# One-core early-fusion block: value product ahead of the scores and in two halves of the heads, bias rows out of the transposes, row scaling and routing weights on GpSimd, another order of work on the engines

## The chip, the cores and the metric

The kernel runs on one core of one Trainium2 chip, as one launch. The time is that of the device for the whole program, in microseconds; the median of the timed runs counts. Five engines work in their own order of instructions and wait for one another by semaphores: TensorE (PE in the rows, its weight loads PEld), VectorE (DVE), ScalarE (ACT), GpSimd (POOL) and SyncE (SP), which issues most DMAs.

## The reference

Patches of 32 images are projected to 192 channels, 32 text rows follow 16 patch rows of each image (48 tokens each, 1,536 in all), then causal attention with 12 heads of 16 and a mixture of 8 experts with the best 2 for each token and a capacity of 480 rows per expert.

```python
h = patches(x) @ W + b + pos_emb              # (32, 16, 192)
h = concat([h, txt], axis=1)                  # (32, 48, 192)
X = layernorm(h)
q, k, v = rope(X @ Wq + bq), rope(X @ Wk + bk), X @ Wv + bv
weights = softmax(where(causal, q @ k.T / 4, -inf))   # per head
h = h + (weights @ v) @ Wo + bo
Y = layernorm(h)
top_p, top_i = top_k(softmax(Y @ gate_w.T), 2); w = top_p / sum(top_p)
# each expert takes its tokens in order, up to 480
z = rms_scaled(2 * Y) * norm_w[e]
y = Y + (silu(z @ w13g[e].T) * (z @ w13u[e].T)) @ w2[e].T
h = h + sum over the two experts of w * y
```

## The kernel before

Tokens lie in 12 tiles of 128 rows (t), which are also 16 pairs of images (j, 96 tokens). Everything is written in raw instructions: each engine has its own list, the order of which is the order of its Python code, and each wait is written out as a semaphore count.

The first 30 us load inputs, make the patch tokens and bring the first tiles to q and k. Then comes a loop over j = 0 to 17, on all engines at once. In the list of TensorE block j does, in this order: `values(j-2)` (probabilities times v), `scores(j)` (mask and q k), `v_product(j-1)`, `turn_probs(j-1)` (transposes of the probabilities), then for some j `qk_product(t)`, `turn_attention(j-2)`, for some j `turn_qk(t)` (transposes of k and q), `project(t)` (output projection and gate logits), `turn_x(t)` (transposes of a normalised tile) and `positions(b)` (ranks of the tokens within the experts). Five dictionaries at the head of the file say for which j these run: MULTIPLIED, X_TURNED, TURNED, PROJECTED and ROUTED. All waits between pairs hold because the banks are few: the scores have one bank pair (`sc[0]`), transposes of probabilities, q and k share `sc[1]`, v and the turned x share `b5`, the values and the ranks share `b6`, and the turned attention and the projection share `b7`.

VectorE does in block j: `divide(j-2)` (softmax denominator), `shift(j)` (maximum and subtraction), `norm2` of the tile before last, `route` in blocks 7, 11 and 15, `residual(t)` of the tile that was projected one block earlier (h, logits, statistics, the two largest logits), `statistics` and `deviation`, `norm1`, `rotate` (rope), `assign` (slots and routing weights). ScalarE does `copy_v`, `copy_probs`, `copy_attention`, `exponent`, `copy_q`, `copy_k`, `copy_x`. It copies v in four instructions of 48 x 96 because the two images lie on different partitions of `v_o`. GpSimd adds the rope parts (`rotated`), raises variances to powers (`rstd`, `power2`), and issues the indirect DMAs that write each token's row to its two slots in HBM (`scatter(t)`, two issues). A row has 192 normalised channels, 8 weights, the token's number, the deviation's inverse and the RMS factor.

After the loop the last tiles are routed (batches 3 and 4), GpSimd writes their slots, and TensorE runs idle matmuls (`stay_warm`, L371, 34 and then 20 of them). When all slots are written, SyncE loads the rows of each expert, and eight experts follow, each with about 14.7 us of matmuls back to back; indirect DMAs add the results to the output.

The ones row that carries the biases is a row of its own in `xT1` and `oT1` (row 64), written once.

Of the kernel before, what the change touches and what calls it, by code (L numbers as in the profile page):

```python
# [11 lines left out]
ALU = mybir.AluOpType  # L12
# [28 lines left out]
ROW = D + E + 3  # L41
W_COL, ID_COL, RSTD_COL, RMS_COL = D, D + E, D + E + 1, D + E + 2
# [6 lines left out]
VCOLS = np.concatenate([np.arange(h * HD, (h + 1) * HD) for h in ORDER])  # L49

# [7 lines left out]
SCATTERED = {8: (0,), 9: (1,), 10: (2,), 12: (3,), 13: (4,), 14: (5,), 16: (6,), 17: (7,), 18: (9, 10, 11)}  # L58
# [3 lines left out]
IDS0 = POW0 + 3  # L62
# [4 lines left out]
def shape_constants():  # L67
# [18 lines left out]
    power = np.full((P, 3), -0.5, np.float32)  # L86
# [18 lines left out]
def build(nc, patches, hinit, posb, tokb, tokw, wqkg, wv, wo, wot, gate, w13, w2, normw,  # L105
          rope, mask, small, order, ident, out):
    slots = nc.dram_tensor("slots", (E * CAP, ROW), F32, kind="Internal").ap()
    with ExitStack() as ctx:
# [59 lines left out]
        ve1 = sb("ve1", [P, NT])  # L168
        rstd1 = sb("rstd1", [P, NT])
        std1 = sb("std1", [P, NT])  # L170
        xn = sb("xn", [P, 2, 2 * P])
        xT0 = sb("xT0", [P, 2, GTOK])
        xT1 = sb("xT1", [D1 + 1, 2, GTOK])
# [12 lines left out]
        oT0 = sb("oT0", [P, 2, GTOK])  # L186
        oT1 = sb("oT1", [D1 + 1, 2, GTOK])
        st2 = sb("st2", [P, 6])
        mv2 = sb("mv2", [P, 2])
        vp = sb("vp", [P, 2, 2])  # L190
        iv = sb("iv", [P, 1])
# [85 lines left out]
        s_gap = sem("logit_gap"); s_ratio = sem("ratio_ready"); s_slot = sem("slot_ready")  # L277
# [14 lines left out]
        def _(sp):  # L292
# [56 lines left out]
            def residual(lo, hi):  # L349
                sp.wait_ge(s_row, hi)  # L350
                sp.dma_start(ho[:, lo:hi, :], h_all[:, lo:hi, :]).then_inc(s_h_out, 16)
# [16 lines left out]
        def _(pe):  # L368
# [18 lines left out]
            def qk_product(t):  # L387
                pe.wait_ge(s_xT, t + 1)
                if t >= 1:
                    pe.wait_ge(s_rot, t)  # L390
                g, lo = (t // GT) % 2, (t % GT) * P
                pe.matmul(qk_o, xT0[:, g, lo:lo + P], wqkg0_sb[:, :], start=True, stop=False)  # L392
                pe.matmul(qk_o, xT1[:, g, lo:lo + P], wqkg1_sb[:, :], start=False, stop=True).then_inc(s_qkp, 1)  # L393
# [56 lines left out]
            def values(j):  # L450
                pe.wait_ge(s_pT, 2 * (j + 1))
                pe.wait_ge(s_v, 4 * (j + 1))
# [20 lines left out]
            def project(t):  # L473
# [6 lines left out]
                pe.matmul(proj_o, oT0[:, g, lo:lo + P], wo0_sb[:, :], start=True, stop=False)  # L480
                pe.matmul(proj_o, oT1[:, g, lo:lo + P], wo1_sb[:, :], start=False, stop=True).then_inc(s_proj, 1)
# [47 lines left out]
            for j in range(NPAIR + 2):  # L529
                if j >= 2:  # L530
                    values(j - 2)
                if j < NPAIR:
                    scores(j)
                if 1 <= j <= NPAIR:
# [3 lines left out]
                    v_product(j - 1)  # L538
                    pe.wait_ge(s_qT, max(t + 1 for i, t in TURNED.items() if i < j))
# [30 lines left out]
                if j in X_TURNED:  # L570
                    pe.wait_ge(s_v, 4 * j)
                    turn_x(X_TURNED[j])
# [81 lines left out]
        def _(act):  # L654
# [30 lines left out]
            def copy_v(j):  # L685
# [3 lines left out]
                for two in range(2):  # L689
                    for odd in range(2):  # L690
                        row, lo = two * HALF, odd * HALF
                        act.copy(vbd[lo:lo + S, j % 2, two, :, odd, 0:HD],  # L692
                                 v_o[row:row + S, :].rearrange("p (a b d) -> p a b d", b=2, d=HD)[:, :, odd, :]).then_inc(s_v, 1)
# [16 lines left out]
            def copy_attention(j):  # L710
                g, lo = (j // GP) % 2, (j % GP) * 2 * S
                act.wait_ge(s_ot, j + 1)
                for o, rows_, n in ((oT0, P, 0), (oT1, D1, 1)):
                    ins = act.copy(o[0:rows_, g, lo:lo + 2 * S].rearrange("p (a b) -> p a b", a=2),
                                   attn_o[n][0:rows_, :].rearrange("p (a b) -> p a b", a=2)[:, :, 0:S])
                ins.then_inc(s_oT, 1)
# [12 lines left out]
            for j in range(NPAIR + 2):  # L729
# [3 lines left out]
                if j >= 2:  # L733
# [64 lines left out]
        def _(dve):  # L798
            dve.memset(idle_sb[:, :], 0.0).then_inc(s_idle, 1)  # L799
            dve.memset(place_sb[:, :], 0.0).then_inc(s_pre, 1)  # L800
            dve.memset(xT1[D1:D1 + 1, :, :], 1.0)
            dve.memset(oT1[D1:D1 + 1, :, :], 1.0)
            dve.memset(qp[:, :], 0.0)
            dve.memset(xn[:, :, D:2 * P], 0.0)
            dve.memset(att[:, D:2 * P], 0.0)
# [22 lines left out]
            def statistics(tiles, n):  # L828
# [11 lines left out]
                dve.tensor_scalar(ve1[:, lo:hi], mv[:, lo:hi, 1], LN_EPS, None, ALU.add).then_inc(s_var1, 1)  # L840

            def deviation(tiles, n):
                lo, hi = tiles[0], tiles[-1] + 1
                dve.wait_ge(s_rstd1, n + 1)
                dve.tensor_tensor(std1[:, lo:hi], ve1[:, lo:hi], rstd1[:, lo:hi], ALU.mult).then_inc(s_std, 1)

            def norm1(t):
# [4 lines left out]
                dve.tensor_scalar(xn[:, t % 2, 0:D], h_all[:, t, :], mv[:, t:t + 1, 0], rstd1[:, t:t + 1],  # L852
# [369 lines left out]
```

## Time and profile before

| What | Value |
|---|---|
| median of 3 runs | 302.86 us (301.74 to 305.04) |
| the profiled execution | 304.01 us |
| its span, first to last instruction | 302.0 us |
| mean granted TensorE clock in it | 0.934 |
| busy PE / DVE / ACT / POOL | 258.4 / 174.4 / 126.8 / 120.4 us |
| start of `values` of blocks 2, 4, 7, 9, 12, 16 | 37.50, 50.72, 75.13, 92.22, 112.58, 138.22 us |
| first slot write of batch 2, last slot write issued | 140.64, 161.99 us |
| first transposes of expert 0 | 169.57 us |

Engine rows give start, duration, engine, line, operation and tiles, and in brackets the idle time of that engine just before, with what ended it. Busy matmuls are pipelined: the distance from start to start says what a step costs in a row of steps. A granted clock of 1.00 is 2.4 GHz, 0.50 is 1.2 GHz.

### The profile page before, as it was taken

How to read it: one execution, taken by the hardware profiler on the slowest of the kernel's cores; microseconds unless marked ns; L12 is line 12 of the kernel's file. 1: busy time of each engine (PE TensorE's matmuls, PEld its weight loads, DVE VectorE, ACT ScalarE, POOL GpSimd, SP SyncE). 2: the span in 40 equal slices, each digit the busy share in tenths (PEclk: the TensorE clock that was granted, in tenths of full speed). 3: DMA queues.
4: the chain of work that ended last, by engine and by line, in shares of the span. 5: the costliest groups of instructions: out<-in, count | busy, mean ns of one | idle time of the engine just before them, and what ended most of it. 6: DMA issues, size and time to landing. Idle time of an engine off the chain costs nothing.

```text
span 302.0 us, 5349 instructions
## 1 busy us (share of the span) xinstructions
PE 258.4 (86%) x1880; PEld 206.3 (68%) x1882; DVE 174.4 (58%) x525; ACT 126.8 (42%) x333; POOL 120.4 (40%) x130
## 2 busy tenths in 40 slices
PE   6797899798879998887359899999999999999920
PEld 2665677576657777555224489898989899999920
DVE  6544455776786876585792344747383838382310
ACT  0233456646727576354050341717171717260400
POOL 7233103233344645403745002727263635454370
PEclk9999789979979999899659999999999999999995
DMA  7931699930001021101202994918172736331331
GB/s 233 300 138 39 149 219 225 191 68 2 2 26 33 29 81 40 37 10 55 70 28 58 249 232 108 232 42 202 52 189 88 154 89 154 64 39 12 37 37 12
DMA packets 26538, 30.40 MB, mean 101 GB/s; under 512 B 3182, under 2 KB 22866, under 8 KB 26513
## 3 DMA queue, kind: packets, MB, share of 16 engines
q1 hardware_dynamic: 19232, 24.01, 30.1%
q0 software_dynamic: 5760, 5.39, 10.7%
q10 hardware_dynamic: 1520, 0.67, 0.9%
q8 instruction: 15, 0.25, 0.3%
q14 instruction: 11, 0.08, 0.1%
HBM read 19.71 MB, written 10.11 MB: 99 GB/s over the span
## 4 chain that ended last, share of the span: by engine, by line
PE 69%; issue 7%; DVE 6%; POOL 6%; DMA 5%; ACT 4%; SPq 1%; POOLq 0%; DVEq 0%; ACTq 0%
PE bank L616 14%; PE scores L438 6%; PE scores L607 5%; PE scores L608 5%; PE scores L601 5%; PE scores L604 5%; PE scores L600 5%; PE bank L461 4%; PE bank L416 3%; DMA early<-in_patches 3%; POOL slots L1132 3%; PE bank L392 2%; PE bank L393 2%; PE scores L445 2%; PE bank L585 2%
## 5 line engine op out<-in xcount | busy, mean ns | idle before, releaser
L1171 POOL DMA_INDIRECT out_rows<-blank,tok x32 | 55.5, 1733 | 76.4 <-DVE blank L1059 69.4
L789 ACT ACTIVATE blank<-scores 128x480 f32<-128x480 f32 x32 | 18.3, 572 | 63.3 <-PE scores L608 63.3
L616 PE MATMUL bank<-w_sb,blank 128*120 128x192 f32 x256 | 42.9, 326 | 0.0
L616 PEld LDWEIGHTS bank<-w_sb,blank 128*120 128x120 f32 x256 | 41.4, 183 | 0.1
L1073 DVE TENSOR_TENSOR blank<-blank,scores 128x480 f32<-128x480 f32 x32 | 20.9, 654 | 30.6 <-ACT blank L789 30.6
L1132 POOL DMA_INDIRECT slots<-rows,slot x24 | 25.8, 1074 | 20.5 <-DVE rows L966 15.1
L692 ACT COPY vbd<-bank 48x96 f32<-48x96 f32 x64 | 15.2, 238 | 40.8 <-PE bank L416 39.6
L600 PE MATMUL scores<-z0h,wah 128*128 128x480 f32 x64 | 25.3, 395 | 0.4 <-ACT z0h L758 0.4
L607 PE MATMUL scores<-z,wbh 128*128 128x480 f32 x64 | 24.2, 378 | 0.3 <-DVE z L1055 0.3
L601 PE MATMUL scores<-z0h,wal 128*128 128x480 f32 x64 | 24.4, 382 | 0.0
L604 PE MATMUL scores<-z0l,wah 128*128 128x480 f32 x64 | 24.4, 381 | 0.0
L1059 DVE SCALAR_TENSOR_TENSOR blank<-bank,keys,blank 120x192 f32<-120x192 f32 x32 | 12.0, 413 | 21.3 <-PE bank L616 21.3
L608 PE MATMUL scores<-z,wbl 128*128 128x480 f32 x64 | 24.2, 379 | 0.0
L438 PE MATMUL scores<-keys,qT 128*48 128x192 f32 x192 | 22.9, 383 | 0.0
L884 DVE TENSOR_REDUCE mx<-scores 128x12 f32<-128x576 f32 x16 | 12.1, 757 | 16.9 <-PE scores L438 16.9
L371 PE MATMUL scores<-idle_sb 128*128 128x512 bf16 x64 | 19.7, 476 | 1.6 <-DVE idle_sb L799 1.2
L1125 POOL TENSOR_TENSOR rows<-vp,small_sb 128x2 f32<-128x2 f32 x12 | 9.3, 775 | 28.4 <-DVE vp L920 28.4
L1107 POOL TENSOR_TENSOR kk<-rc,rs 128x192 f32<-128x192 f32 x12 | 7.1, 595 | 31.9 <-DVE rs L873 31.9
L682 ACT COPY keys<-scores 32x256 f32<-32x256 f32 x48 | 17.4, 362 | 3.2 <-PE scores L400 2.3
L461 PE MATMUL bank<-vbd,pT 128*64 128x34 f32 x384 | 15.1, 232 | 3.7 <-DVE count L952 3.5
L461 PEld LDWEIGHTS bank<-vbd,pT 128*64 128x64 f32 x384 | 13.4, 144 | 6.5 <-issue 6.1
L438 PEld LDWEIGHTS scores<-keys,qT 128*48 128x48 f32 x192 | 14.8, 146 | 3.6
(148 smaller groups left out, 517.9 us busy)
## 6 DMA issues: line engine op xcount, KB each, us to landing
early<-in_w SPq DMA_DIRECT2D x8, 512.0 KB, 4.8
early<-in_w SPq DMA_DIRECT2D x16, 256.0 KB, 6.5
w_sb<-in_w SPq DMA_DIRECT2D x8, 384.0 KB, 3.4
slots<-blank SPq DMA_DIRECT2D x1, 3045.0 KB, 18.8
keys<-slots SPq DMA_DIRECT2D x8, 380.6 KB, 8.4
early<-in_patches SPq DMA_DIRECT2D x4, 384.0 KB, 8.7
h_all<-in_hinit SPq DMA_DIRECT2D x1, 864.0 KB, 6.9
early<-in_tokw SPq DMA_DIRECT2D x1, 576.0 KB, 6.4
```

Source lines behind the costliest of these rows:

```text
L371: pe.matmul(sc[0][:, 0, :], idle_sb[:, 0:P], idle_sb[:, :], start=True, stop=True)
L438: mm = pe.matmul(bank[lo:lo + S, n // 2, c0:c0 + 4 * S], qT[:, g, n, cols], kbd[:, g, n // 2, :, cols], start=False, stop=(n >= 1))
L461: mm = pe.matmul(val_o[lo:lo + HALF, p * w:(p + 1) * w], pT[:, j % 2, p, lo:lo + HALF], vbd[:, j % 2, two, p, :, :].rearrange("p a b -> p ...
L600: pe.matmul(o, wah[:, par, cols], z0h[:, par, :], start=True, stop=False)
L601: pe.matmul(o, wal[:, par, cols], z0h[:, par, :], start=False, stop=False)
L604: pe.matmul(o, wah[:, par, cols], z0l[:, par, :], start=False, stop=False)
L607: pe.matmul(o, wbh[:, par, cols], z1[:, par, :], start=False, stop=False)
L608: mm = pe.matmul(o, wbl[:, par, cols], z1[:, par, :], start=False, stop=True)
L616: mm = pe.matmul(o, hT[:, m, c * CR:(c + 1) * CR], w2_sb[:, par, m, :], start=(m == 0), stop=(m == MH - 1))
L1073: dve.tensor_tensor(hT[:, m, :], sg[:, m % 2, :], up_bank[2 * (m % 2) + 1][:, 0:CAP], ALU.mult).then_inc(s_hT, 1)
L1132: pool.indirect_dma_start(out=slots, out_offset=bass.IndirectOffsetOnAxis(ap=slot[:, 2 * t + k:2 * t + k + 1], axis=0), in_=rows[:, t, :], ...
L1171: pool.indirect_dma_start(out=out, out_offset=bass.IndirectOffsetOnAxis(ap=tok[:, e, c:c + 1], axis=0), in_=yw[:, c, :], in_offset=None, b ...
```

## The change

TensorE: `v_product(j-1)` is moved in front of `scores(j)`, and is eight matmuls of 96 columns instead of four of 192. The weights of v are ordered even heads first, then odd heads; the odd half goes to partitions 64 and up, the two images lie side by side. So ScalarE copies v in two instructions of 48 x 192. Turned x and turned attention are one tile each with both halves and are copied by one instruction instead of two; their bias row comes from a column of ones in `xn` and `att`.

ScalarE: `exponent` ahead of `copy_attention` in the blocks of MULTIPLIED; `copy_x` ahead of `copy_k` and `copy_q`, and k ahead of q.

VectorE: `residual` stands between `divide` and `shift`; `deviation` and `norm2` are gone. In `residual`, one instruction with three columns replaces three with a reciprocal among them. The five instructions of the routing weights leave `assign`.

GpSimd: `rstd` raises two columns per tile (inverse and deviation), `power2` three columns, then a product of one column and the scaling of the tile's 192 channels; `weights(b)`, five instructions with waits between them, in blocks 7, 11, 15 and after the loop. Its queue after the loop was scatter 8, power2(11), scatter 9, 10, 11, and is now scatter 8, power2(11), weights(3), scatter 9, 10, weights(4), scatter 11. The rows in HBM have 202 columns instead of 203. SyncE's writes of the residual wait for `s_res` in place of `s_row`.

```diff
             def v_product(j):
...
-                    pe.wait_ge(s_v, 4 * j)
+                    pe.wait_ge(s_v, 2 * j)
...
-                for x, w, first in ((xT0, wv0_sb, True), (xT1, wv1_sb, False)):
-                    for two in range(2):
-                        mm = pe.matmul(v_o[two * HALF:two * HALF + S, :], x[:, g, lo + two * S:lo + (two + 1) * S],
-                                       w[:, :], start=first, stop=not first)
+                for two in range(2):
+                    for n, w in enumerate((wv0_sb, wv1_sb)):
+                        for odd in range(2):
+                            mm = pe.matmul(v_o[odd * HALF:odd * HALF + S, two * D // 2:(two + 1) * D // 2],
+                                           xT[0:(P, D1 + 1)[n], n, g, lo + two * S:lo + (two + 1) * S],
+                                           w[:, odd * D // 2:(odd + 1) * D // 2], start=(n == 0), stop=(n == 1))
...
                 if j >= 2:
                     values(j - 2)
-                if j < NPAIR:
-                    scores(j)
                 if 1 <= j <= NPAIR:
...
                     v_product(j - 1)
+                if j < NPAIR:
+                    scores(j)
+                if 1 <= j <= NPAIR:
...
             def copy_x(t):
-                act.copy(xT0[:, g, lo:lo + P], x_o[0])
-                act.copy(xT1[0:D1, g, lo:lo + P], x_o[1][0:D1, :]).then_inc(s_xT, 1)
+                act.copy(xT[:, :, g, lo:lo + P], b5[:, 0:2 * P].rearrange("p (n k) -> p n k", n=2)).then_inc(s_xT, 1)
...
-                if j >= 2:
+                if j >= 2 and j not in MULTIPLIED:
+                    copy_attention(j - 2)
+                if j < NPAIR:
+                    exponent(j)
+                if j >= 2 and j in MULTIPLIED:
                     copy_attention(j - 2)
...
-                if j < NPAIR:
-                    exponent(j)
-                if j in TURNED:
-                    copy_q(TURNED[j])
-                    copy_k(TURNED[j])
                 if j in X_TURNED:
                     copy_x(X_TURNED[j])
+                if j in TURNED:
+                    copy_k(TURNED[j])
+                    copy_q(TURNED[j])
...
             def residual(t):
...
-                link(dve.bn_aggr(mv2[:, :], st2[:, :]))
                 if t >= 2:
-                    dve.wait_ge(s_pw, t - 1)
-                link(dve.tensor_scalar(vp[:, t % 2, 0:1], mv2[:, 1:2], LN_EPS, None, ALU.add))
-                link(dve.reciprocal(iv[:, :], vp[:, t % 2, 0:1]))
-                dve.tensor_scalar(vp[:, t % 2, 1:2], iv[:, :], mv2[:, 1:2], RMS_EPS / 4, ALU.mult, ALU.add).then_inc(s_vp2, 1)
+                    dve.wait_ge(s_row, t - 1)
+                link(dve.bn_aggr(mv2[:, t % 2, :], st2[:, :]))
+                dve.scalar_tensor_tensor(vp[:, t % 2, :], small_sb[:, ONE0:ONE0 + 3], mv2[:, t % 2, 1:2],
+                                         small_sb[:, EPS0:EPS0 + 3], ALU.mult, ALU.add).then_inc(s_vp2, 1)
...
                 if j >= 2:
                     divide(j - 2)
+                if j - 1 in PROJECTED:
+                    residual(PROJECTED[j - 1])
                 if j < NPAIR:
                     shift(j)
...
             def power2(t):
                 pool.wait_ge(s_vp2, t + 1)
-                pool.tensor_tensor(rows[:, t, RSTD_COL:RSTD_COL + 2], vp[:, t % 2, :], small_sb[:, POW0:POW0 + 2],
+                pool.tensor_tensor(dev2[:, t, :], vp[:, t % 2, :], small_sb[:, POW0 + GT - 2:POW0 + GT + 1],
                                    ALU.pow).then_inc(s_pw, 1)
+                pool.wait_ge(s_pw, t + 1)
+                pool.tensor_tensor(rows[:, t, RMS_COL:RMS_COL + 1], dev2[:, t, 1:2], dev2[:, t, 2:3], ALU.mult)
+                pool.tensor_scalar(rows[:, t, 0:D], h_all[:, t, :], mv2[:, t % 2, 0:1], dev2[:, t, 0:1],
+                                   ALU.subtract, ALU.mult).then_inc(s_row, 1)
+
+            def weights(b):
+                tiles = BATCHES[b]
+                n, lo, hi = len(tiles), tiles[0], tiles[-1] + 1
+                pool.wait_ge(s_hots, b + 1)
+                pool.wait_ge(s_ratio, b + 1)
+                pool.tensor_scalar(total[:, 0:n], ratio[:, 0:n], 1.0, None, ALU.add).then_inc(s_share, 1)
+                pool.wait_ge(s_share, 4 * b + 1)
+                pool.tensor_tensor(wts[:, 0:n, 0], total[:, 0:n], small_sb[:, NEG0:NEG0 + n], ALU.pow).then_inc(s_share, 1)
+                pool.wait_ge(s_share, 4 * b + 2)
+                pool.tensor_tensor(wts[:, 0:n, 1], wts[:, 0:n, 0], ratio[:, 0:n], ALU.mult).then_inc(s_share, 1)
+                pool.wait_ge(s_share, 4 * b + 3)
+                pool.tensor_tensor(wk[:, 0:n, :, :], hot[:, 0:n, :, :],
+                                   wts[:, 0:n, :].unsqueeze(3).to_broadcast([P, n, 2, E]), ALU.mult).then_inc(s_share, 1)
+                pool.wait_ge(s_share, 4 * b + 4)
+                pool.tensor_tensor(rows[:, lo:hi, W_COL:W_COL + E], wk[:, 0:n, 0, :], wk[:, 0:n, 1, :],
+                                   ALU.add).then_inc(s_weights, 1)
```

## Rows read from the trace of the kernel before

**Rows 1.** Windows by stretch: length, busy us (instructions) per engine, clock, DMA share, GB/s.

```profile
29.97:44.08 14.11, 13.32 (x107) 9.90 (x108) 5.95 (x18) 6.68 (x23) 1.36 (x3) 0.76 0.80 182
...
50.72:75.13 24.41, 21.45 (x211) 15.92 (x210) 16.50 (x63) 14.47 (x49) 7.39 (x16) 0.93 0.49 100
75.13:92.22 17.09, 13.93 (x146) 10.95 (x146) 12.63 (x52) 9.86 (x34) 7.47 (x14) 0.90 0.04 14
...
112.58:138.22 25.64, 20.70 (x251) 15.76 (x251) 16.65 (x66) 13.40 (x45) 8.78 (x11) 0.93 0.11 37
```

**Rows 2.** Timeline of PE: block 3, and the start of block 4.

```profile
44.08 0.89 PE L461 MATMUL bank<-vbd,pT 128*64 128x34 f32 x24
44.80 0.34 PE L429 MATMUL scores<-maskb_sb,identb_sb 128*64 128x384 bf16 x2
...
46.02 0.82 PE L416 MATMUL bank<-wv_sb,xT 128*48 128x192 f32 x8
46.78 0.87 PE L445 MATMUL scores<-ident_sb,pr 128*128 128x128 f32 x6
...
52.03 0.35 PE L429 MATMUL scores<-maskb_sb,identb_sb 128*64 128x384 bf16 x2 [0.42 <-issue]
```

**Rows 3.** Timeline of PE: three of its longer waits in the loop.

```profile
59.48 0.41 PE L384 MATMUL bank<-ident_sb,xn 128*128 128x128 f32 x2 [1.66 <-issue]
...
84.20 1.08 PE L461 MATMUL bank<-vbd,pT 128*64 128x34 f32 x24 [2.35 <-DVE count L952]
...
123.30 0.38 PE L470 MATMUL bank<-ident_sb,att 112*128 112x112 f32 x2 [1.00 <-issue]
```

**Rows 4.** Timeline of DVE around 123 us: logits, the step before the last of these waits.

```profile
123.04 0.15 DVE L912 TENSOR_TENSOR lg<-bank,gx 128x8 f32<-128x8 f32 x1
```

**Rows 5.** Windows on PE: one stretch after the third wait.

```profile
125.75:129.00 3.25, 3.25 (x28) 0.50 0.18 64
```

**Rows 6.** Timeline of ACT in blocks 3 and 4: the copies of q, k and x.

```profile
50.05 0.46 ACT L676 COPY qT<-scores 128x384 f32<-128x384 f32 x1
50.41 1.52 ACT L682 COPY keys<-scores 32x256 f32<-32x256 f32 x4
51.96 0.27 ACT L670 COPY xT<-bank 128x128 f32<-128x128 f32 x1
```

**Rows 7.** Groups by line on POOL, shapes apart: busy us, mean ns, idle before.

```profile
L1107 POOL TENSOR_TENSOR kk<-rc,rs 128x192 f32<-128x192 f32 x12 | 7.1, 595 | 31.9 <-DVE rs L873 31.9
...
L1108 POOL TENSOR_TENSOR kk<-rc,rs 128x64 f32<-128x64 f32 x12 | 3.8, 320 | 0.0
L1100 POOL TENSOR_TENSOR rstd<-ve,small_sb 128x3 f32<-128x3 f32 x3 | 2.6, 857 | 9.7 <-DVE ve L840 9.7
L1100 POOL TENSOR_TENSOR rstd<-ve,small_sb 128x1 f32<-128x1 f32 x3 | 1.8, 604 | 3.3 <-DVE ve L840 3.3
```

**Rows 8.** Groups by line on DVE: the row scaling.

```profile
L928 DVE TENSOR_SCALAR rows<-h_all,mv,rows 128x192 f32<-128x192 f32 x12 | 4.5, 374 | 1.0 <-POOL rows L1125 1.0
```

**Rows 9.** Timeline of DVE after the loop: first and last of the five weight instructions.

```profile
152.25 0.16 DVE L961 TENSOR_SCALAR total<-ratio 128x2 f32<-128x2 f32 x1
...
153.06 0.18 DVE L966 TENSOR_TENSOR rows<-wk 128x16 f32<-128x16 f32 x1
```

**Rows 10.** Timeline of POOL from the first slot write of batch 2 to the last.

```profile
140.64 1.04 POOL L1132 DMA_INDIRECT slots<-rows,slot  x1 [7.94 <-DVE rows L966]
...
142.96 0.76 POOL L1125 TENSOR_TENSOR rows<-vp,small_sb 128x2 f32<-128x2 f32 x1
...
154.03 1.04 POOL L1132 DMA_INDIRECT slots<-rows,slot  x1 [3.19 <-DVE rows L966]
...
156.66 1.48 POOL L1132 DMA_INDIRECT slots<-rows,slot  x1 [0.30 <-issue]
158.44 1.96 POOL L1132 DMA_INDIRECT slots<-rows,slot  x1 [0.30 <-issue]
...
161.99 0.97 POOL L1132 DMA_INDIRECT slots<-rows,slot  x1 [0.30 <-issue]
```

More of the change, by code:

```diff
@@ L85, in shape_constants @@
     experts = np.tile(np.arange(E, dtype=np.float32), (P, 1))
-    power = np.full((P, 3), -0.5, np.float32)
+    small = RMS_EPS / 4
+    line = [-0.5] * GT + [0.5] * GT + [1.0, 1.0 + small, 1.0] + [LN_EPS, small * LN_EPS, LN_EPS] + [-1.0] * GT
+    power = np.tile(np.array(line, np.float32), (P, 1))
     ids = (np.arange(NT)[None, :] * P + np.arange(P)[:, None]).astype(np.float32)
@@ L349, in residual @@
             def residual(lo, hi):
-                sp.wait_ge(s_row, hi)
+                sp.wait_ge(s_res, hi)
                 sp.dma_start(ho[:, lo:hi, :], h_all[:, lo:hi, :]).then_inc(s_h_out, 16)
@@ L391, in qk_product @@
                 g, lo = (t // GT) % 2, (t % GT) * P
-                pe.matmul(qk_o, xT0[:, g, lo:lo + P], wqkg0_sb[:, :], start=True, stop=False)
-                pe.matmul(qk_o, xT1[:, g, lo:lo + P], wqkg1_sb[:, :], start=False, stop=True).then_inc(s_qkp, 1)
+                pe.matmul(qk_o, xT[:, 0, g, lo:lo + P], wqkg0_sb[:, :], start=True, stop=False)
+                pe.matmul(qk_o, xT[0:D1 + 1, 1, g, lo:lo + P], wqkg1_sb[:, :], start=False, stop=True).then_inc(s_qkp, 1)
             def turn_qk(t):
@@ L479, in project @@
                 g, lo = (t // GT) % 2, (t % GT) * P
-                pe.matmul(proj_o, oT0[:, g, lo:lo + P], wo0_sb[:, :], start=True, stop=False)
-                pe.matmul(proj_o, oT1[:, g, lo:lo + P], wo1_sb[:, :], start=False, stop=True).then_inc(s_proj, 1)
+                pe.matmul(proj_o, oT[:, 0, g, lo:lo + P], wo0_sb[:, :], start=True, stop=False)
+                pe.matmul(proj_o, oT[0:D1 + 1, 1, g, lo:lo + P], wo1_sb[:, :], start=False, stop=True).then_inc(s_proj, 1)
             def positions(b, bank):
@@ L688, in copy_v @@
                     act.wait_ge(s_pv, j - 1)
[L689 to L693, printed above, removed]
+                for odd in range(2):
+                    lo = odd * HALF
+                    act.copy(vbd[lo:lo + S, j % 2, :, :, odd, 0:HD],
+                             v_o[lo:lo + S, :].rearrange("p (a b d) -> p a b d", a=2, d=HD)).then_inc(s_v, 1)
             def exponent(j):
@@ L712, in copy_attention @@
                 act.wait_ge(s_ot, j + 1)
[L713 to L716, printed above, removed]
+                act.copy(oT[:, :, g, lo:lo + 2 * S].rearrange("p n (a b) -> p n a b", a=2),
+                         b7[:, 0:2 * P].rearrange("p (n a b) -> p n a b", n=2, a=2)[:, :, :, 0:S]).then_inc(s_oT, 1)
             def weight(b):
@@ L839, in statistics @@
                 dve.wait_ge(s_stat, stat[0])
[L840 to L845, printed above, removed]
+                dve.tensor_scalar(ve1[:, :, lo:hi], mv[:, lo:hi, 1].unsqueeze(1).to_broadcast([P, 2, len(tiles)]),
+                                  LN_EPS, None, ALU.add).then_inc(s_var1, 1)
             def norm1(t):
@@ L983, in _ @@
             patch_tokens(1, b7)
-            for t in range(GT):
-                deviation((t,), t)
-            dve.wait_ge(s_std, GT)
+            dve.wait_ge(s_rstd1, GT)
             rotate(0)
@@ L1003, in _ @@
                     dve.tensor_copy(before_sb[:, :], orderf_sb[:, :])
-                if j - 2 in PROJECTED:
-                    norm2(PROJECTED[j - 2])
                 if j in ROUTED:
                     route(ROUTED[j])
-                if j - 1 in PROJECTED:
-                    residual(PROJECTED[j - 1])
                 if j in STATISTICS:
@@ L1158, in _ @@
                     rotated(MULTIPLIED[j])
+                if j in ROUTED:
+                    weights(ROUTED[j])
             scatter(8)
             power2(11)
-            for t in SCATTERED[NPAIR + 2]:
-                scatter(t)
+            weights(3)
+            scatter(9)
+            scatter(10)
+            weights(4)
+            scatter(11)
             pool.wait_ge(s_h_out, 64)
```

74 lines of the change are left out of this document (31 added, 43 removed).

## The prediction

> **What bounds the kernel now.** I read the windows by stretch first. From 30 to 138 us, the loop, TensorE is busy for most of each stretch, and the clock column is below 1.00 in several of them [rows 1]: what is not TensorE's own work there is its waits, plus the half-speed stretches. The reader should turn the clock into time: 0.93 over 24.41 us means that 0.07 x 24.41, or 1.7 us, of full-speed time was lost. Within such a stretch the clock is at 0.50 throughout [rows 5], and the ones that I followed in the loop came after a piece in which TensorE had waited, for 1.66, 2.35 or 1.00 us [rows 3]. Second, the timeline of TensorE, for the cost of each step by the distance of starts: `values` takes 0.72 us, `scores` 1.22, `v_product` 0.76 [rows 2]. Third, the queue of GpSimd after the loop: from the first slot write of batch 2 at 140.64 us to the last at 161.99 it is the chain, with one idle stretch of 3.19 us [rows 10]; the experts cannot begin before the last slot is written. From 169.57 us on nothing changes: eight experts run back to back on TensorE, and no edit touches their instructions except for one column less in each row. So two numbers decide: how much earlier the loop hands batch 2 to GpSimd, and how much longer GpSimd's queue becomes.
>
> **v in two halves, ahead of the scores.** Columns and passes on TensorE stay the same: 4 matmuls x 192 columns before, 8 x 96 after, both alternating between the two halves of the output partitions. Each matmul has two records. The 24 records of `values`, with only 34 columns each, go by in 0.72 us, 30 ns a record; 16 records of v at 0.76/16 = 48 ns are above that, so I cost the halving at nothing. Bounds: 0 (it can't go below, since the columns stay) and 0.76 us a pair, if a record cost as much as before in spite of half the columns. The new place fills a hole: where the scores wait for the copied keys, as at 52.03 us for 0.42 us [rows 2], v now runs. ScalarE's copies of v fall from four instructions to two and start about 1.2 us earlier in the block; that matters in the blocks without `qk_product` (8 and 12 to 15), where ScalarE's chain v, probabilities, attention ends at `project`.
>
> **Copies of x ahead of k and q.** This part works against the rest. `turn_x` is the last step of a block, so the copies of k and q, which stood ahead of the copy of x, now queue behind its wait. One copy of x of 256 columns lies between the 128-column copy, 0.27 us, and the 384-column one, 0.46; I take 0.37. Then 1.52 for k, about 0.4 for q [rows 6], and 0.1 to 0.2 for semaphores: 2.45 us after `turn_x` the scores of the next block may start, if they need the tile just turned. TensorE arrives there after 0.72 + 0.76 = 1.48 us. The wait is 1.0 us in blocks 2, 4, 5 and 6, the four whose newest tile was turned one block earlier; later blocks have a block of slack.
>
> **Block by block.** (A) To 44.08 us: `v_product(0)` goes into TensorE's wait for the second tile's keys, and k is copied first; the statistics of the second group, with a longer power on GpSimd, then end the next wait. The stretch loses 0.24 x 14.11 = 3.4 us to the clock [rows 1], and one of the two falls may go. I take -1.0 us, bounds -2.7 and +0.5.
> (B) Blocks 4 to 6, 50.72 to 75.13 us. Block 4 ends with the 1.66 us wait for `turn_x` [rows 3]. Its chain is shift, statistics, `rstd` on GpSimd, `norm1`. `residual` leaves it (it runs while the scores are made), but the shift starts 0.76 us later plus the 1.0 us for the copies, and the power has 6 columns: from 604 ns for one and 857 for three [rows 7], an estimated 1.25 us, 0.4 more. About -0.15 us in all. Block 5 gets the whole 1.0 us; block 6 loses a small wait and gains one, -0.2. Sum +0.6, with the one clock fall as now; -1.1 without it, +2.4 with a second.
> (C) Blocks 7 and 8, to 92.22 us. The 2.35 us wait is for VectorE's `count`, since values and ranks share a bank [rows 3]. `norm2`, `deviation` and its wait for GpSimd leave the list ahead of it (about 1.5 us), the shift is 0.76 us later: -0.7. In block 8 `residual` no longer stands behind the shift, so `turn_attention`, which waits for the logits, goes at once: -0.8. Sum -1.5; -3.2 if the clock stays up, +0.3 if `residual` delays the shift by as much as it saves.
> (D) Blocks 9 to 11: -0.2. `project` in block 9 waits longer, since attention is now copied after the exponent; block 10 loses its wait.
> (E) Blocks 12 to 15, 112.58 to 138.22 us: 25.64 us with TensorE busy for 20.70, of which 1.8 are lost to the clock [rows 1], so 18.9 us of work and 6.7 of loss. The typical wait is the 1.00 us at 123.30 [rows 3]; it ended when VectorE had made the logits at 123.04 [rows 4], behind the shift. After the change these stand ahead of the shift, and five instructions of `assign` (152.25 to 153.24 us in the later batch, 1.0 us [rows 9]) are gone. What I leave is about 0.45 us a block, `project` waiting for the copied attention, and some 0.3 for the ranks: 1.65 in all, 18.9 + 1.65 = 20.55, so -5.1 us; -2.5 if the clock falls here as now and each block keeps 0.2 us more.
>
> **GpSimd's queue after the loop (F).** Before: 21.35 us from 140.64 to 161.99 [rows 10]. The 3.19 us idle in it was for the weights on VectorE, and it goes. Added are 16 instructions: two per tile for three tiles and five per batch for two batches, besides the third column of three powers. A two-input product costs 320 ns at 64 columns and 595 at 192 [rows 7], so about 0.2 at a few; the scaling of 192 channels, not seen on GpSimd, lies between 0.2 and 0.6, and I take 0.45, nearer to the two-input row of the same size; VectorE does it in 374 ns [rows 8]. Per tile: 0.2 + 0.45 + 0.1 for the wait + 0.1 for the column = 0.85. Per batch: 0.6 to 0.8 for the power, four small ones at 0.2 to 0.28, four waits at 0.1: 2.1 with the step to the next. So 3 x 0.85 + 2 x 2.1 = 6.75, less 3.19, is +3.55; and batch 2 starts about 0.4 us earlier against the loop's end, since VectorE's five instructions are off its way and GpSimd's stand in it: +3.1 us. Bounds: 0.6 and 1.6 give +1.4; 1.3 and 3.2 give +6.7. VectorE's waits there (`route(4)` now waits for `weights(3)`) are hidden: GpSimd is the later one. SyncE's residual writes move from `s_row` to an earlier semaphore, and cost nothing.
>
> The Trainium skill (GPSIMD Engine Reference, Engine selection) tells to keep elementwise work on VectorE, as GpSimd is about twice as slow with two inputs and near line rate with one. The rows give 595 against 374 ns, 1.6 times, for unlike operations. By the page the scaling would be near 0.37, and the sum 0.25 us lower. The same page (Specifications) says that the two engines share SBUF interfaces, with contention when VectorE reads two inputs; this trace agrees in the slot writes of 1.48 and 1.96 us instead of 0.97 while VectorE's weight splits ran [rows 10]. By it the weights of batch 4 would suffer as well, 0.5 to 1.0 us more.
>
> **Sum.** -1.0 + 0.6 - 1.5 - 0.2 - 5.1 + 3.1 = -4.1 us on the profiled execution's 304.0 (span 302.0, 2.0 around it), which lies 1.15 above the median of the runs. On the median: 302.86 - 4.1 = 298.8 us. The runs shown lie 1.1% apart, so 1% is about what can be told from no change.
>
> **Rivals.**
> 1. The clock stays up: falls come after waits, and with fewer waits the falls of B, C and A go. 1.7 us each, two of them: 295.4. For it: blocks 9 to 11 have small waits and no fall. Against: the waits of 1.0 us in blocks 2, 4, 5 and 6 are new, and as long as the one at 123.30.
> 2. The order of copies costs more than v's place gives: a second fall in B and one kept in A, +1.7 each: 302.2. It decides if the copies end over 2.5 us after `turn_x`.
> 3. `residual` ahead of the shift only moves the wait: VectorE's divide, residual and shift take some 3.7 us a block, and if the shift is late, scores and exponent wait instead. E gives -2.5 instead of -5.1: 301.4.
> 4. Slower: GpSimd's short instructions with a wait each cost far more than an interpolated 0.2 us. At a mean of x us for each of the 16, F is 16x - 3.6; I have 0.42. From 0.67 the change gains nothing. At 0.95, little above the powers' 604 to 857 ns, F is 11.6 and the time 307.3. For it: no row shows so small a product on GpSimd, nor a wait on itself. Against: the 64-column product at 320 ns.
> 5. It doesn't do what it says: half-width matmuls cost as whole ones. 16 pairs x 0.76 is 12 us, a third of it in waits: 307.
>
> **Chances.** Forecast 0.45 (296.5 to 301 by its own terms), rival 1 0.15, rival 2 0.15, rival 3 0.11, rival 4 0.10, rival 5 0.04. 80% lie between 294.5 and 304.0. Faster by over 1% (under 299.8): about 0.7 of the forecast, all of rival 1, and some of 2 and 3: 0.53. Slower by over 1% (over 305.9): rivals 4 and 5, 0.14. Within: 0.33.
>
> **What would show it.** Starts of the `values` blocks: 12 to 16 closer together by over 1 us each on average; a wait of about 1 us ahead of the scores of blocks 4, 5 and 6, ended by ScalarE's copies; no idle stretch on GpSimd between its first slot write of batch 2 and the last, which are some 25 us apart; the experts' stretch as long as before. The prediction is wrong if v's 16 records take over 0.9 us, if one added GpSimd instruction of few columns is above 0.5 us, or if the loop ends less than 5 us earlier.

## The result, and the profile after

The changed kernel takes 305.05 us in the median of 20 runs (302.85 to 307.99), the kernel before 301.84 (299.35 to 305.33). The ratio is 1.0106, with a 95% interval of 1.0080 to 1.0132: it is 1% slower. The 20 runs of the changed kernel fall into two groups, 8 from 302.85 to 303.41 us at a mean granted clock of 0.936 and above, 12 from 304.59 us up at 0.931 and below, and the median lies in the upper one. The profiled execution after took 304.59 us, its span is 302.8. Forecast were 298.8 us, so the direction was wrong too.

The loop as a whole ended as much earlier as was forecast. TensorE's windows block by block, from the start of `values` to the next (length, busy us with instructions, granted clock, DMA share, GB/s); the rows are blocks 4 to 8, then blocks 12 to 15 in one:

```profile
49.03:58.19 9.16, 6.99 (x80) 1.00 0.97 204
58.19:68.76 10.57, 9.69 (x81) 0.68 0.32 71
68.76:75.64 6.88, 6.00 (x77) 1.00 0.00 0
75.64:83.76 8.12, 6.67 (x88) 1.00 0.02 4
83.76:89.64 5.88, 5.40 (x76) 1.00 0.01 3
109.42:130.96 21.54, 18.59 (x283) 1.00 0.14 46
```

`values` of block 16 starts at 130.96 us instead of 138.22: 7.26 us earlier, where 7.2 were forecast. Blocks 12 to 15 take 21.54 instead of 25.64 [rows 1]. But block 5 lasts 10.57 us at a mean clock of 0.68. The new wait for the copies ahead of the scores, forecast at 1.0 us, is there in blocks 4, 5 and 6 at 0.88 us each (first, third and fourth row of TensorE's timeline; the second row is the wait at the end of block 4). Behind them stand TensorE's windows in block 5 up to the second of these waits, in it, and after it:

```profile
51.48 0.35 PE L433 MATMUL scores<-maskb_sb,identb_sb 128*64 128x384 bf16 x2 [0.88 <-ACT qT L680]
...
57.85 0.41 PE L386 MATMUL bank<-ident_sb,xn 128*128 128x128 f32 x2 [1.29 <-issue]
...
60.65 0.53 PE L433 MATMUL scores<-maskb_sb,identb_sb 128*64 128x384 bf16 x2 [0.88 <-ACT qT L680]
...
71.21 0.35 PE L433 MATMUL scores<-maskb_sb,identb_sb 128*64 128x384 bf16 x2 [0.88 <-ACT qT L680]
```

```profile
58.19:59.77 1.58, 1.58 (x41) 1.00 0.93 186
59.77:60.65 0.88, 0.01 (x2) 0.53 0.88 128
60.65:66.30 5.65, 5.65 (x25) 0.50 0.20 61
```

The clock was full until this wait began, fell in its first moments, and stayed at 0.50 to 66.30 us, while TensorE was busy. Before it fell, TensorE had waited 1.29 us at the end of block 4 and 0.88 us within it.

The time went into GpSimd's queue after the loop; these rows answer to [rows 10]. Shown are the first write of batch 2, then the next tile's power, product, scaling and write, the last tile's scaling, the weights of batch 3 from their first instruction to the write behind them, the two slow writes, and the last one:

```profile
133.31 1.11 POOL L1134 DMA_INDIRECT slots<-rows,slot  x1 [0.84 <-issue]
...
135.71 0.91 POOL L1105 TENSOR_TENSOR dev<-vp,small_sb 128x3 f32<-128x3 f32 x1
136.69 0.19 POOL L1108 TENSOR_TENSOR rows<-dev 128x1 f32<-128x1 f32 x1
136.87 1.02 POOL L1109 TENSOR_SCALAR rows<-h_all,mv,dev 128x192 f32<-128x192 f32 x1
138.07 1.09 POOL L1134 DMA_INDIRECT slots<-rows,slot  x1 [0.18 <-issue]
...
146.35 1.01 POOL L1109 TENSOR_SCALAR rows<-h_all,mv,dev 128x192 f32<-128x192 f32 x1
147.34 0.23 POOL L1117 TENSOR_SCALAR total<-ratio 128x2 f32<-128x2 f32 x1
147.65 0.73 POOL L1119 TENSOR_TENSOR wts<-total,small_sb 128x2 f32<-128x2 f32 x1
...
149.04 0.22 POOL L1126 TENSOR_TENSOR rows<-wk 128x16 f32<-128x16 f32 x1
150.10 1.10 POOL L1134 DMA_INDIRECT slots<-rows,slot  x1 [0.84 <-issue]
151.51 2.00 POOL L1134 DMA_INDIRECT slots<-rows,slot  x1 [0.30 <-DVE slot L953]
153.82 1.97 POOL L1134 DMA_INDIRECT slots<-rows,slot  x1 [0.30 <-issue]
...
161.08 0.98 POOL L1134 DMA_INDIRECT slots<-rows,slot  x1 [0.30 <-issue]
```

From the first write to the last are 27.77 us, before 21.35. Read the gaps too: 0.84 us lie between the last instruction of the weights and the write, against 0.18 behind the scaling. Beside the two slow writes VectorE split the experts' weights, four subtractions of which these are the first and the last:

```profile
151.44 1.23 DVE L1023 TENSOR_TENSOR wal<-early,wah 128x1024 fp32r<-128x1024 f32 x1
...
154.86 1.22 DVE L1025 TENSOR_TENSOR wbl<-early,wbh 128x1024 fp32r<-128x1024 f32 x1
```

Behind the last write comes a cost that no step of the prediction had. TensorE's timeline: the idle matmuls, those after the wait for the slots, the first transposes of expert 0. Then its windows over the first two.

```profile
150.44 9.74 PE L373 MATMUL scores<-idle_sb 128*128 128x512 bf16 x33 [0.24 <-issue]
163.50 7.21 PE L373 MATMUL scores<-idle_sb 128*128 128x512 bf16 x19 [3.32 <-DMA slots<-rows,slot]
170.55 0.98 PE L590 MATMUL bank<-ident_sb,blank 120*128 120x120 f32 x8
```

```profile
150.44:163.50 13.06, 9.74 (x34) 0.76 0.12 44
163.50:170.55 7.05, 7.00 (x20) 0.61 0.87 217
```

The idle matmuls end 3.32 us before the slots have landed; after that idle piece the clock is low, and the next 20 need 7.05 us. VectorE had the rows of expert 0 ready near 169.0 us (its last step starts at 168.61 and takes 0.42). From the last write to the first transposes it is 9.47 us, before 7.58.

So against the profiled execution of before: loop -7.26, up to the first write -0.07, queue +6.42, start of the experts +1.89, the experts -0.18: +0.8 us of span, as the two spans say. That execution was a long one, 2.2 us above the median of the 20 runs, and the one after lay 0.5 us below its own; these are the rest of the measured +3.2.

### The profile page after: what moved, and what is told of

Its sections match the earlier page's. It is cut to its first block and busy times, and to the rows that moved or that the text cites. A ratio compares the mean times of both kernels' runs of the same rounds, so it can differ in the third digit from the quotient of the medians.

```text
span 302.8 us, 5527 instructions
## 1 busy us (share of the span) xinstructions
PE 257.2 (85%) x2008; PEld 207.9 (69%) x2010; DVE 162.4 (54%) x458; ACT 122.0 (40%) x273; POOL 147.4 (49%) x179
## 5 line engine op out<-in xcount | busy, mean ns | idle before, releaser
L1134 POOL DMA_INDIRECT slots<-rows,slot x24 | 26.9, 1122 | 9.4 <-issue 9.1
L373 PE MATMUL scores<-idle_sb 128*128 128x512 bf16 x64 | 21.6, 513 | 4.8 <-DMA slots<-rows,slot 3.3
L710 ACT COPY pT<-scores 128x384 f32<-128x384 f32 x32 | 14.0, 482 | 18.7 <-PE scores L449 18.5
L373 PEld LDWEIGHTS scores<-idle_sb 128*128 128x128 bf16 x66 | 8.0, 126 | 17.6 <-issue 9.7
L442 PE MATMUL scores<-keys,qT 128*48 128x192 f32 x192 | 19.9, 345 | 0.0
L449 PE MATMUL scores<-ident_sb,pr 128*128 128x128 f32 x96 | 15.3, 300 | 0.0
```

The lines of the kernel that those rows point to most:

```text
L373: pe.matmul(sc[0][:, 0, :], idle_sb[:, 0:P], idle_sb[:, :], start=True, stop=True)
L442: mm = pe.matmul(bank[lo:lo + S, n // 2, c0:c0 + 4 * S], qT[:, g, n, cols], kbd[:, g, n // 2, :, cols], start=False, stop=(n >= 1))
L1134: pool.indirect_dma_start(out=slots, out_offset=bass.IndirectOffsetOnAxis(ap=slot[:, 2 * t + k:2 * t + k + 1], axis=0), in_=rows[:, t, :], ...
```

## The experiments

**The kernel before once more.** No edit.

> The kernel before once more, for a trace of an execution near its median (the one that the prediction was worked out on lay 2.2 us above it). T, with the 7.3 us of the loop measured against a long execution: the values of block 16 start 2 to 3 us earlier than 138.22, near 135.7, from fewer stretches at half clock, and the stretch from there to the first transposes is 31.3 us as before. Rival: the loop is as long as in the profile, and the shorter executions differ in the experts.

It took 301.05 us, span 299.0. Its windows of TensorE for blocks 4 to 8 and for 12 to 15:

```profile
48.60:57.69 9.09, 7.01 (x72) 1.00 0.99 205
57.69:64.33 6.64, 6.64 (x72) 1.00 0.70 146
64.33:71.37 7.04, 6.17 (x69) 1.00 0.01 2
71.37:80.44 9.07, 6.71 (x79) 0.97 0.01 2
80.44:88.11 7.67, 6.86 (x67) 0.82 0.09 29
108.47:134.12 25.65, 20.54 (x250) 0.93 0.11 37
```

Block 16 starts at 134.12 us, 4.1 earlier than in the execution that I had read, and block 5 takes 6.64 us at full clock instead of 8.26 at 0.79. Beside this execution the change gains 3.16 us in the loop, not 7.26: 2.7 in blocks 7 and 8, 4.1 in blocks 12 to 15 and 0.2 elsewhere, less 3.9 in block 5. The accounts close here as well: -3.16, -0.08, queue 22.23 to 27.77 (+5.54), start of the experts 7.82 to 9.47 (+1.65), the experts -0.15, sum +3.8 of span. From block 16 to the first transposes are 32.48 us here, not 31.3, so that half of the expectation failed. It is one execution; in the nine others below that keep the changed kernel's order of v, scores and residual, block 16 starts between 130.43 and 133.45 us.

**Scaling and weights back to VectorE, each alone and both.**

```diff
-                pool.tensor_scalar(rows[:, t, 0:D], h_all[:, t, :], mv2[:, t % 2, 0:1], dev2[:, t, 0:1],
...
+                dve.tensor_scalar(rows[:, t, 0:D], h_all[:, t, :], mv2[:, t % 2, 0:1], dev2[:, t, 0:1],
...
-            weights(3)
...
+                dve.wait_ge(s_ratio, b + 1)
+                link(dve.tensor_scalar(total[:, 0:n], ratio[:, 0:n], 1.0, None, ALU.add))
+                link(dve.reciprocal(wts[:, 0:n, 0], total[:, 0:n]))
```

> The row scaling of each tile goes back to VectorE (one instruction a tile behind the shift, as in the kernel before); the small product and the weights stay on GpSimd. Theory T (the loop's gain of 7 us is real, and GpSimd's longer queue after the loop eats it): three scalings of 1.02 us leave the queue between the first slot write of batch 2 and the last, 27.8 us becomes 24.7; TensorE's idle piece of 3.3 us ahead of the slots' landing all but goes, so the warm-up matmuls run at full clock again, another 1.5 us: 300.5 us. Rival C (the clock and the cold start of expert 0 cost most, the queue little): 303.5. Rival P (the prediction's price, 0.45 us a scaling): 303.6.

> The five weight instructions of each batch go back to VectorE behind the slots' addresses; the scaling stays on GpSimd. T: a batch of weights costs GpSimd 1.9 to 2.2 us, and 0.84 us instead of 0.3 before the next slot write, so two batches and the earlier start of batch 2 take 6 to 7 us off the last slot write; TensorE's 34 idle matmuls are then the later end and hold the first transposes to about 165 us, so some 5.5 us are gained: 299.5. Rival W (VectorE's weights only bring back the idle time of 3.2 us that GpSimd had in the kernel before): 302.5.

> Scaling and weights both on VectorE: what is left of the change is the order of TensorE, ScalarE and VectorE, v in halves, the merged copies, the power of three columns and the small product. T: the loop still hands batch 2 over 6 to 7 us earlier than in the kernel before (VectorE's added steps cost some 0.4 us a block at most), and the last slot is written near 152 us; the idle matmuls hold expert 0 to about 163: 297. Rival L (the profiled execution of the kernel before was a long one, so that the loop's gain is nearer to 4 us): 299.5. Rival V (the loop was only short because VectorE had been relieved): 301.5, as before.

Scaling back: 303.71 us; weights back: 298.60; both: 296.11 us. The ratios to the kernel before, run beside each, are 1.011 (1.007 to 1.016), 0.990 (0.983 to 0.996) and 0.982 (0.977 to 0.988), against 1.011 of the changed kernel. In the last one `values` of block 16 starts at 131.10 us and the queue is 20.70 us long. So VectorE's relief was no part of the loop's gain (rival V falls), and the scaling and the weights on GpSimd cost 8.9 us by the medians, 8.5 by the ratios. T's 297 came out there, though the last write is issued at 154.27 us and not near 152. The weights are the dear part, with 6.5 us alone by the medians and 6.3 by the ratios, and the queue is 22.25 us long without them, 5.5 less; so rivals W and C fall. The scaling alone gave 1.3 by the medians and nothing by the ratios, where I had expected 4.5; with the weights back it is worth 2.5 us (298.60 to 296.11). The timeline of GpSimd with the scaling back says why so little came:

```profile
137.27 0.19 POOL L1117 TENSOR_TENSOR rows<-dev 128x1 f32<-128x1 f32 x1
138.13 1.04 POOL L1142 DMA_INDIRECT slots<-rows,slot  x1 [0.67 <-POOL rows L1117]
```

Without the scaling the write comes 0.67 us behind the short product, so a tile takes 1.85 us from the power to the write (136.28 to 138.13) instead of 2.36: an instruction of 1.02 us saves 0.51, as if part of the write's start-up had run beside it. Only the last tile's scaling, which has no write behind it, saves nearly its whole length: it started 0.99 us before the weights (146.35 and 147.34 us). The queue is 25.73 us long, 2.04 less; rival P, which has the same time, put it at 1.35. TensorE was still idle for 4.18 us ahead of the slots' landing there, so the second part of my expectation failed too.

**More idle matmuls.**

```diff
-            stay_warm(34)
+            stay_warm(48)
```

> Only the idle matmuls ahead of the wait for the slots go from 34 to 48, in the changed kernel. T: they end when the last slot lands, near 163.4 us, instead of 3.3 us earlier; the clock stays up, the 20 that follow take 4.3 us instead of 7.2, and the first transposes start when VectorE's rows are ready, 1.5 us earlier: 303.5, with the long executions of 305 to 308 us rarer. Rival Z (the rows' arrival ends last anyway): 305, no change.

305.06 us, ratio to before 1.012 (1.006 to 1.019): no gain, against T and as rival Z had it. In its trace T's mechanism is there: the 20 matmuls take 4.49 us, from the last write to the first transposes it is 7.75 us instead of 9.47, and from the start of block 16 to the first transposes are 37.85 us, in the changed kernel 39.59. But block 16 starts 0.96 us later in this execution. What the cold start costs in the median is not shown.

**Residual behind the shift, and v behind the scores,** each undone on the kernel with both parts back (296.11 us). The first edit is shown; the second puts `scores(j)` ahead of `v_product(j-1)` again in TensorE's list.

```diff
                 if j >= 2:
                     divide(j - 2)
-                if j - 1 in PROJECTED:
-                    residual(PROJECTED[j - 1])
                 if j < NPAIR:
                     shift(j)
...
+                if j - 1 in PROJECTED:
+                    residual(PROJECTED[j - 1])
```

> On the kernel with scaling and weights on VectorE (296.1 us): the residual and logits of a tile go back behind the shift of the same block; all else stays. By the prediction's part E, turn_attention waits for these logits, so the 12 blocks that hold a projection get back part of a 1.0 us wait, 3 to 5 us in all: 299 to 301. By its rival 3 the wait only changes its place: 296 to 297.

> On the same kernel: v's matmuls go back behind the scores, in halves as they are; ScalarE's copies follow them. If v fills the time in which the scores wait for the copied q (three waits of 0.88 us are left as it is), these become 1.6 us each, and in the blocks where ScalarE's chain of v, probabilities and attention ends at the projection some 0.5 us come back: 296.1 + 2.2 + 2 = 300. Rival: shift and exponent then start 0.76 us earlier in each block and give it back: 296 to 297.

With the residual behind the shift 306.44 us, far more than any theory had; block 16 starts at 140.30. Eight blocks (4 to 6, 8, 10, 12 to 14) last 0.8 to 1.5 us longer each. The waits in front of `turn_attention` are back in blocks 12, 13 and 14, longer than the 1.00 us of [rows 3]; each ends when VectorE has made the logits, behind the shift (last row, for block 13):

```profile
120.19 0.38 PE L474 MATMUL bank<-ident_sb,att 112*128 112x112 f32 x2 [1.22 <-issue]
...
126.98 0.38 PE L474 MATMUL bank<-ident_sb,att 112*128 112x112 f32 x2 [1.51 <-issue]
...
133.77 0.38 PE L474 MATMUL bank<-ident_sb,att 112*128 112x112 f32 x2 [1.52 <-issue]
```

```profile
126.72 0.15 DVE L910 TENSOR_TENSOR lg<-bank,gx 128x8 f32<-128x8 f32 x1
```

With v behind the scores 300.97 us, the three waits of 0.88 us are 1.56 each, as expected, and block 16 starts at 134.03; this execution was the shortest of its ten, 2.1 us below the median. Ratios to before: 1.018 (1.008 to 1.029) with v ahead only, 0.999 (0.994 to 1.003) with the residual ahead only, 0.982 with both. Block 16 starts at 140.30, 134.03 and 131.10 us. So neither order alone makes this kernel faster than the kernel before. The fourth case, both undone with all else as it is, was not run; the kernel before (134.12 and 138.22 us) differs from it in the copies and the halves too. v ahead of the scores makes the shift later, and the reading that fits these rows is that this is cheap only if the logits no longer stand behind it.

**Weight splits later.** On the same kernel VectorE's splits wait for the slots; those for expert 1 stand behind `z_rest(0)`.

```diff
-            for e in range(2):
-                for n in range(2):
-                    split_rest(e, n)
+            dve.wait_ge(s_disp, 32 * NT)
+            for n in range(2):
+                split_rest(0, n)
             scale(0)
             z_rest(0)
+            for n in range(2):
+                split_rest(1, n)
```

> On the same kernel: VectorE's weight splits for expert 0 wait for the last slot write and run while the rows come in; those for expert 1 run behind z_rest of expert 0. If the two slot writes of 1.59 and 1.97 us are slow because the splits run beside them, all twelve take 0.97 to 1.1 and expert 0 starts 1.6 us earlier: 294.5. If they are slow for a reason of their own, they stay, and the time is 296 or more.

295.36 us, ratio to before 0.980 (0.971 to 0.989). The slow writes, 1.59 and 1.97 us before this edit, are now as short as the others; the timeline of GpSimd for the last three:

```profile
150.51 0.97 POOL L1135 DMA_INDIRECT slots<-rows,slot  x1 [0.30 <-issue]
151.79 0.97 POOL L1135 DMA_INDIRECT slots<-rows,slot  x1 [0.31 <-issue]
153.07 0.97 POOL L1135 DMA_INDIRECT slots<-rows,slot  x1 [0.30 <-issue]
```

So they were slow because the splits ran beside them. Only part of the 1.6 us arrives: the 54 idle matmuls, from 146.68 us on without a gap, now end last (first transposes at 161.27 us).

**The forms of the scaling,** on the changed kernel.

> The changed kernel, with another instruction in place of the row scaling on GpSimd (so the scaled rows are not computed): an addition of two inputs for tiles 0, 4, 8; one product with a value per partition for 1, 5, 9; a subtraction and a product with constants for 2, 6, 10; a plain copy for 3, 7, 11; all 128 x 192 in fp32. If the two steps make the scaling cost 1.02 us, the form with two constants costs 1.0 too, and the single product some 0.6; if the values per partition make it, the constants cost 0.6 or less and the single product about 1.0; the addition costs 0.6 as in the key rotation, the copy less.

Groups by line on GpSimd, shapes apart: constants, one product with a value per partition, addition, copy.

```profile
L1114 POOL TENSOR_SCALAR rows<-h_all 128x192 f32<-128x192 f32 x3 | 2.6, 875 | 0.0
L1112 POOL TENSOR_SCALAR rows<-h_all,dev 128x192 f32<-128x192 f32 x3 | 2.3, 781 | 0.0
...
L1110 POOL TENSOR_TENSOR rows<-h_all 128x192 f32<-128x192 f32 x3 | 1.5, 505 | 0.0
L1116 POOL COPY rows<-h_all 128x192 f32<-128x192 f32 x3 | 1.0, 348 | 0.0
```

Only these durations are read from this run: its one execution took 301.37 us and leaves the scaled rows out. Neither account fits alone. With one input, one step already costs 781 ns, more than the addition of two inputs, and two steps with constants 875; two with values per partition took 1.02 us.

**Keys copied first, the small product on VectorE, and both,** on the kernel with late splits (295.36 us). The last two also have 24 idle matmuls ahead of the wait for the slots in place of 34.

```diff
-                if j in X_TURNED:
-                    copy_x(X_TURNED[j])
                 if j in TURNED:
                     copy_k(TURNED[j])
                     copy_q(TURNED[j])
+                if j in X_TURNED:
+                    copy_x(X_TURNED[j])
...
-                pool.tensor_tensor(rows[:, t, RMS_COL:RMS_COL + 1], dev2[:, t, 1:2], dev2[:, t, 2:3], ALU.mult)
...
+                dve.tensor_tensor(rows[:, t, RMS_COL:RMS_COL + 1], dev2[:, t, 1:2], dev2[:, t, 2:3], ALU.mult)
```

> On the kernel with late splits (295.4 us): ScalarE copies k, q and then x, where the change has x, k, q. If the copies' order costs what the three waits of 0.88 us ahead of the scores of blocks 4 to 6 show, they go, and with them, perhaps, the half-clock stretches of blocks 2 and 5 (1.7 us each): 291 to 293. Rival: x is then copied behind both, v ahead of the scores waits for it by as much, and the time is 295 to 296.

> On the kernel with late splits: the small RMS product goes to VectorE too (the idle matmuls go from 34 to 24, so that they do not become the later end). GpSimd then has the power alone between two tiles' slot writes: 0.27 us of product and wait go, and 0.68 us from the product to the next write becomes 0.2 as in the kernel before; three times 0.75 is 2.2 us: 293.2. If the 0.68 us stay whatever stands ahead of the write, only 0.8 us are gained: 294.6.

> Both of these edits together. If each gives what its theory says: 295.4 - 2.6 - 2.2 = 290.6, or 289 with a half-clock stretch less. If the copies' order only moves the wait: 293.

Keys first: 295.96 us, ratio to before 0.982 (0.975 to 0.989), no gain, as the rival had it. The windows of its blocks 5 and 7, and the wait that block 7 has now:

```profile
57.57:64.19 6.62, 6.62 (x81) 1.00 0.63 140
...
70.41:80.05 9.64, 6.88 (x88) 1.00 0.01 3
```

```profile
72.33 0.87 PE L419 MATMUL bank<-wv_sb,xT 128*48 128x96 f32 x16 [1.02 <-ACT xT L675]
```

Block 5 loses its waits and its low clock, 9.03 us to 6.62, but blocks 7 and 11 give 1.2 us each back, waiting for x (1.02 us in block 7), and block 9 gives 0.7. The small product on VectorE: 295.98 us, ratio 0.981 (0.972 to 0.990), no gain and more than either account had. The write starts 0.19 us after the power again, so the 0.68 us did come from the short product, but GpSimd then stands still for 2.46 us before batch 3: VectorE's addresses and weights are the later end, and the queue is 19.09 us as before the edit. Both: 294.19 us (293.38 to 296.21), ratio to before 0.974 (0.968 to 0.981). That is the lowest median here, and below both kernels, but above both of its forecasts (290.6 and 293); that it beats the late splits alone is not shown, as the two intervals overlap.

## Why the prediction was wrong

**Part F was too small; this is the first step that failed.** The queue was to grow by 3.55 us; it grew by 6.42 against the execution it was costed on. By its own terms: a tile costs 1.41 us more from the power to the next write (2.36 against 0.95 in [rows 10]), forecast 0.85, most of the difference being the scaling, 1.02 us and put at 0.45. Three tiles are 4.2 instead of 2.6. The two batches cost 2.54 and 2.33 instead of 2.1 each: the instructions were sized well (0.58 to 0.88 for the power, 0.19 to 0.27 for the small ones), the 0.84 us in front of the next write were not in the sum. 0.5 us came from a longer overlap of two writes with the splits, and 0.3 from the other writes, five of which took 1.09 to 1.11 us where four of the five took 0.97 to 1.04 before. Idle time that went was 3.5 us. Rival 4 named the place: F = 16x - 3.6 with the measured 6.35 gives x = 0.62, just below its point of 0.67. One sign of being wrong, an added instruction of few columns above 0.5 us, came true in the power of the weights (0.58 to 0.88 us); as the sum itself had that power at 0.6 to 0.8, it was no test. That the two-input row was the nearest for the scaling was my choice, and it was the wrong one.

The Trainium skill (GPSIMD Engine Reference, Engine selection) has one-input work on GpSimd near line rate and two-input work about twice as slow as on VectorE. The scaling, with one input, took 1.02 us on GpSimd and 0.37 on VectorE [rows 8], and among GpSimd's forms one input with arithmetic, 0.78 to 1.02 us, was slower than the addition of two, 0.51; only the copy, 0.35, was quicker. The measurement decides. The Trainium skill's contention between GpSimd and two-input work on VectorE (the same page, Specifications) agrees with the late splits: 1.97 us became 0.97. No run shows that the shared interfaces are the reason. The weights of batch 4, for which the prediction feared this too, began at 157.08 us, after the splits had ended.

**No term for the experts' start; the second step.** +1.65 to +1.9 us in the profiled executions. The prediction wrote that this stretch would be as before; it held from the first transposes on, but 34 idle matmuls that ended with the slots in the old queue end too early for a longer one. Its size does not follow the idle piece alone: with the scaling back that was 4.18 us and the 20 matmuls behind it took 6.18, with the weights back 2.31 us and they took 4.49. Taking the idle piece away gave the 1.7 us back in a trace and nothing in the median, so what this step cost the measured time stays open.

**The loop: right in its sum by luck, and on one execution.** -7.2 forecast, -7.26 measured beside the execution it was read from. But the parts missed and cancelled. Up to block 4 it was -1.7 (A: -1.0); blocks 7 and 8 gave -3.1 (C's bound without the low clock, -3.2), blocks 12 to 15 -4.1 (E: -5.1), blocks 9 to 11 -0.6 (-0.2), blocks 4 to 6 +2.2 (B: +0.6; its bound with a second stretch of low clock, +2.4, and so rival 2 in this execution). Subtracting from the median what was read in one long execution was the third failing step: its loop was 4.1 us longer than one near the median, and by (1 - clock) x length its blocks 2 to 15 lost 6.5 us to the clock, the other's 3.3. Against that run the gain is 3.2, so the loop falls 4.0 us short of its forecast there, the handover and the queue cost 2.4 more than theirs, and the start of the experts 1.65: together, less 0.15 in the experts, the distance from -4.1 to +3.8.

**The rest.** v's 16 records of a pair last 0.85 us at full clock, as its 8 did before (0.82 to 0.85): halving cost nothing, and rival 5 falls. Rival 3, that the residual's new place only moves a wait, falls: undone on the kernel with both parts back, it costs 10 us. The clock stayed up in block 8, as rival 1 hoped, but not in 2 and 5. In the four traces on the late splits it fell in block 8 as well (0.77), so these falls differ from execution to execution. That the copies' order makes the fall in block 5 is not shown. With the keys first on the late splits block 5 was at full clock in both executions, and with x first at 0.67 to 0.82 in eight; but in two with x first, one of them the run with 48 idle matmuls, it was at full clock in spite of the same wait (block 2 had the longer stretch instead, 9.01 us at 0.62 against 7.07 at 0.76 in the changed kernel), and in the kernel before, which copies the keys ahead of x, it was at 0.79 once and at full clock once. The window of block 5 and the wait in it, with 48 idle matmuls:

```profile
62.02:69.72 7.70, 6.82 (x81) 1.00 0.18 51
```

```profile
64.48 0.35 PE L433 MATMUL scores<-maskb_sb,identb_sb 128*64 128x384 bf16 x2 [0.88 <-ACT qT L680]
```

At full clock on both sides the order of the copies is worth 1.1 us in block 5 (7.70 against 6.62); that it costs time in the median is not shown, since blocks 7, 9 and 11 take it back.

## What to carry to other kernels

Before moving small steps to an engine whose queue ends last, cost the start-up of what comes next on it as well as the steps, and read one execution near the median beside the one at hand. Here taking back either of two reorderings lost the whole gain over the kernel before, so try such steps as a pair too. A sum that comes out right says little until its parts do. Where matmuls fill a wait for the clock's sake, their number belongs to the length of that wait; here more of them restored the start of the next stage in a trace, and the time did not follow.

## What had not been expected of the hardware

- On GpSimd a one-input instruction with per-partition scalars (128 x 192, fp32) took 1.02 us with two steps and 0.78 with one, an addition of a tile to itself 0.51, a copy 0.35.
- A slot write started 0.67 to 0.85 us after a short GpSimd instruction, 0.18 to 0.20 after one of 0.7 to 1.0 us, and 0.30 after another write.
- Slot writes took 0.97 to 1.13 us, and 1.48 to 2.00 while VectorE subtracted two fp32 inputs of 128 x 1024; with the subtractions moved, 0.97 to 0.98 again.
